# Experts, weight folding, feed-forward and state space output in another form in a nine-stage kernel

## The diff under test

Six edits, in one kernel:

- attention: the maxima run six steps ahead instead of four;
- folding: the part of the Hadamard transform between 128-blocks is computed on VectorE by sums and differences, so that 12 products of 512 columns are left; the loads are on two queues, the down weights first, with a semaphore for each;
- feed-forward: no hardware loop; statistics for each chunk, two buffers for the features; the low parts of the weights on VectorE and GpSimd in turn; TensorE waits for the pieces that it uses next;
- experts: no hardware loop; the indirect DMAs read their indices in place; gathers and scatters are issued in turn, a scatter five experts behind; no small GpSimd instruction ahead of each DMA;
- experts' end: the sums are read back in four pieces, each added when it lands;
- state space: four transposes for the output, the skip by four VectorE operations, then the gate from SBUF.

```diff
-LEAD = 4
+LEAD = 6
# mlp_weights
-                for i, (which, moving) in enumerate(products):
-                    mm = nc.tensor.matmul(ps[n % 2][:, 0:width], had[:, which, :], moving, start=(i == 0), ...
+                    nc.tensor.matmul(ps[n % 4][:], had[:, 2, :], moving, start=True, stop=True).then_inc(folded, 1)
...
+            for stage in range(STAGES):
...
+                for to, op in ((plus, ALU.add), (minus, ALU.subtract)):
+                    ins = nc.vector.tensor_tensor(to, lower, upper, op)
# mlp_layer
+        def wait_pieces(engine, n):
+            engine.wait_ge(w_lo_v, START + n // 2)
+            engine.wait_ge(w_lo_p, START + n // 2)
-            pe.wait_ge(w_lo, START + len(PIECES))
-            with pe.Fori(0, NC - 1) as c:
-                chunk(c, False)
+            for c in range(NC):
+                for j in range(KI):
+                    gate_and_up(c, j)
...
-            layer_norm_statistics(nc, v, x_res, stats, mv, rstd, dve, var_ready, std_ready)
+            statistics(0)
+            low(0, 4)
+            normalize(0)
# experts
-                carry_on_pool(nc, waits_p, 1 + STEP // G + m, carried, carried_before)
-                nc.gpsimd.indirect_dma_start(sums_dram[n % 2], bass.IndirectOffsetOnAxis(slot[n][:, 0:1], 0), y[n % R][:], None,
+                nc.gpsimd.indirect_dma_start(sums_dram[e % 2], bass.IndirectOffsetOnAxis(slot_token[:, e:e + 1], 0), y[e % R][:], None,
...
+            for e in range(E + LAG):
+                if e < E:
+                    gather(e)
+                if e >= LAG:
+                    scatter(e - LAG)
...
+            for i in range(BACK):
+                v.wait_ge(back[i], START + 32)
+                mine = x_res[:, BT * i:BT * i + BT, :]
+                nc.vector.tensor_tensor(mine, mine, odd[:, BT * i:BT * i + BT, :], ALU.add).then_inc(summed, 1)
# state_space_layer
-                        nc.tensor.matmul(at, y_tok[:, h, :], ident[:], start=True, stop=False)
-                        mm = nc.tensor.matmul(at, skip[:, h, :], xs[:, par, h, tok], start=False, stop=True)
+                        mm = nc.tensor.transpose(ps_x[:, P * h:P * h + P], y_tok[:, h, :], ident[:])
...
+                    for h in range(NH):
+                        ins = nc.vector.scalar_tensor_tensor(yT[:, h, :], xs[:, par, h, tok], skip_c[:, h:h + 1], ps_x[:, P * h:P * h + P], ALU.mult, ALU.add)
...
-                    nc.vector.tensor_tensor(zT[:], ps_x[:].rearrange("p (h d) -> p h d", h=NH), gate[:, par, :, tok], ALU.mult).then_inc(zT_ready, 1)
+                    nc.vector.tensor_tensor(zT[:], yT[:], gate[:, par, :, tok], ALU.mult).then_inc(zT_ready, 1)
```

More of the change, by code:

```diff
@@ L743, in mlp_weights @@
         raw_ug = sb("raw_ug", [P, KD, 2 * INTER], F32)
-        raw_dn = sb("raw_dn", [P, KI, D], F32)
+        sum_ug = sb("sum_ug", [P, KD, 2 * INTER], F32)
+        raw_dn = [sb(f"raw_dn{i}", [P, KI, D], F32) for i in range(2)]
         had = sb("had", [P, 4, P], F32)
@@ L755, in mlp_weights @@
[L755 to L762, removed]
+        STAGES = 3
@@ L775, in _ @@
         def _(pe):
[L776 to L780, removed]
-                for i, (which, moving) in enumerate(products):
-                    mm = nc.tensor.matmul(ps[n % 2][:, 0:width], had[:, which, :], moving, start=(i == 0),
-                                          stop=(i == len(products) - 1))
-                mm.then_inc(folded, 1)
+            pe.wait_ge(had_in, START + 16)
@@ new lines, in _ @@
+            for n, (dst, of) in enumerate(jobs):
+                if n < KI // 2:
+                    pe.wait_ge(dn_ready, START + 2)
+                else:
+                    pe.wait_ge(ug_ready, START + 2 * (of[1] + 1))
+                if n >= 4:
+                    pe.wait_ge(scaled, START + n - 3)
+                if n < KI // 2:
+                    moving = raw_dn[STAGES % 2][:, 2 * n:2 * n + 2, :].rearrange("p c n -> p (c n)")
+                    nc.tensor.matmul(ps[n % 4][:], had[:, 2, :], moving, start=True, stop=True).then_inc(folded, 1)
+                else:
+                    a1, c = of
+                    nc.tensor.matmul(ps[n % 4][:], had[:, 0, :], sum_ug[:, a1, 512 * c:512 * c + 512], start=True, stop=True).then_inc(folded, 1)
@@ new lines, in _ @@
+            v.wait_ge(dn_in, START + 16)
+            for stage in range(STAGES):
+                span = 1 << stage
+                lower, upper = (raw_dn[stage % 2][:].rearrange("p (g two s) n -> p g two (s n)", two=2, s=span)[:, :, i, :] for i in range(2))
+                plus, minus = (raw_dn[(stage + 1) % 2][:].rearrange("p (g two s) n -> p g two (s n)", two=2, s=span)[:, :, i, :] for i in range(2))
+                for to, op in ((plus, ALU.add), (minus, ALU.subtract)):
+                    ins = nc.vector.tensor_tensor(to, lower, upper, op)
+                    if stage == STAGES - 1:
+                        ins.then_inc(dn_ready, 1)
+                    else:
+                        step.done(ins)
+                if stage < STAGES - 1:
+                    step.wait()
@@ new lines, in _ @@
+            v.wait_ge(ug_in, START + 16)
+            for c in range(QU):
+                at = slice(512 * c, 512 * c + 512)
+                nc.vector.tensor_tensor(sum_ug[:, 0, at], raw_ug[:, 0, at], raw_ug[:, 1, at], ALU.add).then_inc(ug_ready, 1)
+                nc.vector.tensor_tensor(sum_ug[:, 1, at], raw_ug[:, 0, at], raw_ug[:, 1, at], ALU.subtract).then_inc(ug_ready, 1)
+                if c == 0:
+                    v.wait_ge(scales_in, START + 64)
+                scale(c)
+            for n in range(KI // 2, len(jobs)):
+                scale(n)
@@ L807, in mlp_layer @@
         sb, pb, sem, start = allocators(nc, ctx, name)
[L808 to L812, removed]
+        stats = sb("stats", [P, 2, CT, 6], F32)
+        mv = sb("mv", [P, 2, CT, 2], F32)
+        rstd = sb("rstd", [P, 2, 3, CT], F32)
+        h_tok = sb("h_tok", [P, 2, CT, D], F32)
+        hT = [sb(f"hT_{part}", [P, 2, KD, CW], F32R) for part in ("hi", "lo")]
         ug = [sb(f"ug_{part}", [P, KD, 2 * INTER], F32R) for part in ("hi", "lo")]
@@ L841, in to_features, with gate_and_up @@
                             mm = nc.tensor.transpose(ps_t[r][:, 256 * k + 128 * tl:256 * k + 128 * tl + 128],
-                                                     h_tok[:, 2 * r + tl, 128 * k:128 * k + 128], ident[:])
+                                                     h_tok[:, c % 2, 2 * r + tl, 128 * k:128 * k + 128], ident[:])
                     mm.then_inc(hT_psum, 1)
-            def chunk(c, last):
-                pe.wait_ge(lo_ready, START + 2 * c + 2)
-                for j in range(KI):
[L848 to L855, removed]
+            def gate_and_up(c, j):
+                if j == 0:
+                    pe.wait_ge(lo_ready, START + 2 * c + 2)
+                if c == 0 and j % 4 == 0:
+                    wait_pieces(pe, 4 * (j // 4 + 1))
+                n = KI * c + j
+                if n >= 2:
+                    pe.wait_ge(mid_ready, START + n - 1)
+                for at, ps in ((0, ps_u), (INTER, ps_g)):
+                    for k in range(KD):
+                        mm = three(nc, ps[j % 2][:], [w[:, k, at + P * j:at + P * j + P] for w in ug], [h[:, c % 2, k, :] for h in hT],
+                                   k == 0, k == KD - 1)
+                mm.then_inc(gu_psum, 1)
@@ new lines, in down @@
+            def down(c, t):
+                if t % 2 == 0 and c >= 1:
+                    pe.wait_ge(x_done, START + 2 * (c - 1) + t // 2 + 1)
+                if c == 0 and t == 0:
+                    wait_pieces(pe, len(PIECES))
+                for j in range(KI):
+                    if t == 0:
+                        pe.wait_ge(mid_lo, START + KI * c + j + 1)
+                    mm = three(nc, ps_y[t // 2][:, D * (t % 2):D * (t % 2) + D], [m[:, j, P * t:P * t + P] for m in mid], [w[:, j, :] for w in dn],
+                               j == 0, j == KI - 1)
+                if t % 2 == 1:
+                    mm.then_inc(y_psum, 1)
@@ L856, in chunk @@
+            to_features(0)
+            for c in range(NC):
+                for j in range(KI):
+                    gate_and_up(c, j)
+                if c + 1 < NC:
                     to_features(c + 1)
                 for t in range(CT):
[L858 to L864, removed]
@@ L865, in chunk @@
-                    if t % 2 == 1:
-                        mm.then_inc(y_psum, 1)
-            to_features(0)
-            pe.wait_ge(w_lo, START + len(PIECES))
-            with pe.Fori(0, NC - 1) as c:
-                chunk(c, False)
-            chunk(NC - 1, True)
+                    down(c, t)
         @block.gpsimd
@@ L876, in _ @@
             for n, (w, hi, lo) in enumerate(PIECES):
-                pool.wait_ge(w_hi, START + n + 1)
-                nc.gpsimd.tensor_tensor(lo, w, hi.bitcast(F32), ALU.subtract).then_inc(w_lo, 1)
-            with pool.Fori(0, NC) as c:
```

(219 more changed lines are left out.)

178 lines of the change are left out of this document (71 added, 107 removed).

## The computation

```python
x = x + attn1(norm(x))     # 16 heads, causal, rotary
x = x + ffn(norm(x))       # Hadamard transforms around a gated feed-forward, 256 -> 1024 -> 256
x = x + attn2(norm(x))
x = x + ffn(norm(x))       # the same weights
x = x + attn3(norm(x))
x = x + experts(norm(x))   # 64 experts, 128 slots each
x = x + state_space(norm(x))
x = x + experts(norm(x))   # the same weights

# ffn
x = fwht(x * SU_ug) / SCALE
x_up   = x @ W_up.T   * (Wscale_ug[:INTER] * SCALE)
x_gate = x @ W_gate.T * (Wscale_ug[INTER:] * SCALE)
x = fwht(silu(x_gate) * x_up * SU_dp) / SCALE
x = x @ W_down.T * (Wscale_dp * SCALE)

# state space, at its end
y_ssd = y_ssd + D * ssm_in
y_ssd = y_ssd * silu(gate)
out = residual + y_ssd @ out_proj_w
```

## Where the time went without the edit

| what | value |
|---|---|
| time, median of 3 runs | 4194.89 us (4189.03 to 4196.52) |
| the profiled execution: time / span | 4201.58 / 4199.9 us |
| busy: TensorE, VectorE, ScalarE, GpSimd | 3325.2 / 2177.5 / 1691.8 / 1273.0 us |
| folding, first load issued to last product | 805.1 to 866.3 us |
| first feed-forward, to the load of attention 2 | 868.9 to 1175.6 us |
| second experts, first gather to the last sum | 3907.6 to 4149.4 us |
| reading both sums back, then adding them | 25.69, then 8.89 us |

### Profiler output for the unedited kernel

How to read it: one execution, slowest core, us unless ns; L and a number is a source line. 1 busy time by engine, 2 the same in 40 slices (tenths; PEclk the granted TensorE clock), 3 DMA queues, 4 the chain that set the end, 5 groups by cost and what they waited for, 6 DMA issues and landing times. The chain is left out here.

```text
span 4199.9 us, 60170 instructions
## 1 busy us (share of the span) xinstructions
PE 3325.2 (79%) x20508; PEld 2123.8 (51%) x20508; DVE 2177.5 (52%) x4985; ACT 1691.8 (40%) x3538; POOL 1273.0 (30%) x1468
## 2 busy tenths in 40 slices
PE   5888889789969898989987989998255389994452
PEld 2344435368844444537873444455145357764342
DVE  2766667332256676753226766674722344547321
ACT  1444546423325555663323555565011155541110
POOL 5324241122222222123231221214177200003573
PEclk9899999989979999999997999998577599995676
DMA  4222122100033223200003322313277300003676
GB/s 125 53 58 53 40 62 47 45 1 0 0 73 71 46 66 66 45 14 0 0 13 74 76 58 51 75 34 101 81 158 152 107 1 1 1 17 122 146 157 177
DMA packets 249288, 258.77 MB, mean 62 GB/s; under 512 B 34768, under 2 KB 224336, under 8 KB 248656
## 3 DMA queue, kind: packets, MB, share of 16 engines
q1 hardware_dynamic: 223024, 215.45, 20.4%
q0 software_dynamic: 24576, 37.77, 5.1%
q10 hardware_dynamic: 1440, 2.36, 0.4%
HBM read 167.44 MB, written 86.84 MB: 61 GB/s over the span
## 5 line engine op out<-in xcount | busy, mean ns | idle before, releaser
L681 DVE TENSOR_REDUCE attn_m<-attn_ps_a 128x1 f32<-128x512 f32 (+3 forms) x1920 | 1108.7, 628 | 348.3 <-PE attn_ps_a L523 201.1
L611 ACT ACTIVATE attn_probs<-attn_ps_s 128x512 f32<-128x512 f32 (+2 forms) x1920 | 941.6, 562 | 402.6 <-PE attn_ps_s L455 322.8
L455 PE MATMUL attn_ps_s<-attn_qs,attn_ks 99*128 99x512 bf16 (+3 forms) x2304 | 696.2, 333 | 129.1 <-ACT attn_probs L611 68.9
L523 PE MATMUL attn_ps_a<-attn_ks,attn_qs 96*128 96x512 bf16 (+3 forms) x2304 | 728.6, 337 | 19.8 <-DVE attn_m L681 11.3
L414 POOL TENSOR_SCALAR_AFFINE_SELECT attn_probs<-attn_probs 128x512 f32<-128x512 f32 x384 | 247.2, 649 | 1067.0 <-ACT attn_probs L611 1063.4
L473 PE MATMUL attn_ps_o<-attn_probs,attn_v_aug 128*32 128x512 f32 (+3 forms) x4608 | 457.6, 516 | 4.4 <-POOL attn_probs L414 4.4
L455 PEld LDWEIGHTS attn_ps_s<-attn_qs,attn_ks 99*128 99x128 bf16 x2304 | 209.2, 98 | 481.9 <-ACT attn_probs L611 185.7
L526 PE MATMUL attn_ps_a<-causal_q,ident_b 128*128 128x128 bf16 x1536 | 316.8, 225 | 0.0
L523 PEld LDWEIGHTS attn_ps_a<-attn_ks,attn_qs 96*128 96x128 bf16 x2304 | 227.6, 99 | 151.5 <-DVE attn_m L681 56.2
L884 POOL TENSOR_TENSOR mlp_mid_lo<-mlp_whole,mlp_mid_hi 128x512 fp32r<-128x512 f32 x128 | 164.1, 1287 | 393.5 <-ACT mlp_mid_hi L901 393.5
L473 PEld LDWEIGHTS attn_ps_o<-attn_probs,attn_v_aug 128*32 128x32 f32 x4608 | 123.3, 112 | 247.6 <-issue 201.6
(11 more groups left out here) (279 smaller groups left out, 6163.0 us busy)
## 6 DMA issues: line engine op xcount, KB each, us to landing
stacks<-attn_cq SPq DMA_DIRECT2D x96, 384.0 KB, 2.4
attn_qs<-stacks SPq DMA_DIRECT2D x576, 64.0 KB, 3.5
attn_ks<-stacks SPq DMA_DIRECT2D x270, 128.0 KB, 4.1
moe1e_w_gu<-in_gate_up SPq DMA_DIRECT2D x64, 192.0 KB, 3.3
moe2e_w_gu<-in_gate_up SPq DMA_DIRECT2D x64, 192.0 KB, 3.3
moe_rows<-moe_rows SPq DMA_DIRECT2D x16, 640.0 KB, 4.3
moe_sums<-moe_zeros SPq DMA_DIRECT2D x2, 4224.0 KB, 17.1
moe_sums<-x_res SPq DMA_DIRECT2D x2, 4096.0 KB, 14.2
```

Source lines behind the costliest of these rows:

```text
L455: mm = nc.tensor.matmul(bank[:, w * i:w * i + w], ks[r][0:KALL, h, 128 * kt:128 * kt + 128], qs[r][0:KALL, c, h, q0 - 512 * c:q0 - 512 * c ...
L523: mm = nc.tensor.matmul(bank[:, w * i:w * i + w], qs[r][0:KSUM, qt // 4, h, 128 * (qt % 4):128 * (qt % 4) + 128], ks[r][0:KSUM, h, k0:k0 + w],
L611: nc.scalar.activation(to, of, ACT.Exp, scale=DH ** -0.5).then_inc(p_ready, 1)
L681: nc.vector.tensor_reduce(to, of, AX.X, ALU.max, negate=False).then_inc(mine(u), 1)
```

## A guess before measuring

Stages stand behind barriers, so their savings add up: experts 77, reading back 13, folding 28, feed-forwards 20 and 8, state space 35, maxima 0, in sum 181 us; 4195 - 181 = 4014 us, range 3960 to 4070.

## Timing with the edit

Faster: a run takes 3.9% less time than it did.

The kernel now takes 4030.8 us, median of 4 runs (4026.1 to 4035.3), against 4194.4 us before: a ratio of 0.9612, 95% interval 0.9595 to 0.9628. That is 163.6 us less. The two profiled executions differ by 169.5 us of span, and the stages stand behind barriers, so their lengths can be subtracted one by one. The borders are read from the timelines: the first load or first instruction of each stage.

A forecast was written before the change was run, and what follows sets the result against it.

The forecast's parts named there:

- the state space: State space stage: dropping skip products and replacing the turn's other half by transposes saves 1.1 us in 32 pieces, 35 us.
- the earlier start of the feed-forwards: Feed-forward stages: first product starts after about 9 us instead of 19, saving 20 us in two layers.
- the reading back in pieces: End of the experts: reading sums back in pieces hides most of 8.9 us of additions, saving 13 us in two layers.
- the folding: Folding stage: 128 down-weight records shrink to four wide products, stage ends near 838 instead of 866 us, saving 28 us.
- the experts: Experts' loops: without small GpSimd instructions each expert saves 0.6 us, about 77 us for 64 experts in two layers.
- the unrolled chunks: Feed-forward stages: unrolling the chunks saves some 8 us more in two layers.
- the maxima: Three attentions: maxima six steps ahead; TensorE waits only 11 us for them in all, so counted as 0.
- The rival outcome of the forecast: Experts' loops: late scatters make an expert 5.2 us, losing 190 us, kernel near 4280 us; chance of slower 0.02.

## Afterwards

### Why the prediction was right or wrong

The total came out 16.8 us above the forecast of 4014 us and inside its range. Four terms held or came near: the state space gave 35.6 us for 35 forecast, the earlier start of the feed-forwards 20.6 for 20, the reading back in pieces 15.6 for 13, and the folding 33.8 for 28. Three did not: the experts, the unrolled chunks and the maxima.

- **The main cause of the gain is in the experts' loops, 57.7 us in two layers, and most of it is the order of the DMAs.** The forecast put the gain down to the small GpSimd instructions ahead of each DMA, whose removal was to give 0.6 us an expert. That step was wrong. The price of a gather and a scatter without waits held (3.19 us for 3.1 forecast), but removing the small instructions does not lead there by itself. With these instructions put back alone, the loop of one layer took 219.8 us instead of 211.6 and the kernel 4047.7 us; with four gathers in a row and then four scatters put back alone, 231.2 us and 4072.9 us; with both, the loop took 241.9 us, against 239.8 us before the change. So the order alone is worth 19.6 us of the 28.2 that a layer gained, the small instructions alone 8.2. A small instruction overlaps the DMA issue ahead of it: the gather behind it starts 1.98 us after the scatter, and 1.90 us without it. What costs is that four scatters in a row wait for each other: the third may start only when the first has landed. In one round of the kernel with the order put back it started 4.6 us after the first, where 3.8 us would do without a wait, and the gathers that could fill this time have already been issued. With one gather between two scatters the landing is covered, and GpSimd issues without a wait, 3.19 us an expert. With the scatters still four in a row but eight experts behind, the loop took 235.9 us, and a third scatter whose product had been done 19 us before still started 5.8 us after the first; so it is the landing, not the product, that they wait for. The forecast names this wait, 1.2 us in a round of four, and gives it no price of its own: 0.3 us an expert, which is what the order put back cost in that round (3.49 for 3.19 us an expert).
- **The size of that term was 77 us and 57.7 were measured.** In the steady rounds an expert gained 0.54 us instead of 0.6 (3.73 to 3.19 us), which makes 30 us from the first scatter to the 57th. The forecast multiplied by all 64 experts, but the start of a layer and its last eight experts gave 2 us back; the last scatters have no gathers to stand between them. So the loop gained 28.2 us, not 38.5.
- **The unrolled feed-forward chunks were to give 8 us and cost 13.5.** The forecast priced the unrolling without a row that shows its worth, and overlooked what moved into the chunk. Before, the next chunk's four normalizations ran at the chunk's start, 1.4 us in all. Now they stand behind the fourth product of the chunk on VectorE, take 3.1 us there beside GpSimd, and hold back the fifth product, for which TensorE waits 0.83 us in each chunk: 36.2 us a chunk instead of 35.3. With these four operations spread over four steps a chunk took 35.1 us and the kernel 4011.8 us; from the first product to the end the two feed-forwards then took 285.4 and 286.4 us, 2.8 us less than before, so even without this delay no 8 us would have come.
- **The maxima six steps ahead were to give nothing and gave 19.7 us between the two profiled executions.** The forecast looked at one line of the page, TensorE's 11 us of idle time ahead of the products of the maxima, and not at the transposes of the maxima, which were not among the page's costliest groups. There TensorE waited 20.4 us in the second attention alone, and 6.2 us after. With four steps put back alone the kernel took 4052.4 us, 21.6 us more, and the second attention 704.3 us again.

The last two misses, 21.5 us too little and 19.7 us too much, nearly cancel, and most of what the experts gained came from a change to which the forecast gave no share. That the total came out so near is in part luck.

The rival outcome of the forecast, scatters landing so late behind gathers that an expert takes 5.2 us, did not come: an indirect scatter lands 4.6 us after its issue (median), as in the kernel before (4.7 us), with gathers in between.

### What to carry to other kernels

Where one engine issues DMAs that must wait for earlier ones, look at what stands between two that depend on each other: here, gathers issued in a block ahead of the scatters did not cover the scatters' landing, and the same gathers between them did. A wait is sized from a waits table of the whole stage, since a line with few instructions can hold the wait and miss the list of costly groups. When an operation is moved to another place in a loop, check what queues behind it there, and its duration there too.

### What the runs showed of the hardware

- Four 128x256 normalizations on VectorE took 1.38 us with GpSimd idle, at the first chunk's start, and 3.13 us beside GpSimd's subtractions, where GpSimd was busy from 1963.83 to 1966.74 us with a gap of 0.21 us. Spread singly beside the same subtractions they took 0.96 to 1.39 us each. A VectorE product that read one operand from PSUM kept 0.69 us beside GpSimd (at 1950.99 us of the kernel with spread normalizations, beside a subtraction from 1951.10 us). By the Trainium skill (GPSIMD Engine Reference, Specifications) GpSimd shares its SBUF interfaces with VectorE, with contention for VectorE instructions in a two-port mode or with two SBUF inputs. This trace agrees that they hold each other up, with 3.13 for 1.38 us; it does not show in which mode the normalizations ran.
- In the second experts the granted clock of TensorE was 0.72 of full speed before and 0.90 after, with TensorE busy 132.5 of 244 us before and 121.5 of 216 us after. These are means of a stretch in which the clock moved between its two levels (1.2 and 2.4 GHz). Before, TensorE got its rows in bursts of four; now it gets one expert's rows every 3.2 us. The clock went with the order of the DMAs: in the changed kernel with four gathers and then four scatters put back it was 0.74, with these scatters eight experts behind 0.73, with the small GpSimd instructions put back as well 0.72, and with the small instructions put back alone 0.89.
